# Linear attention and a mixture of experts: eight first tiles from four groups, and other work beside the first tiles' hidden parts

**Profile.** The page is one execution under the profiler, slowest core; times in us unless marked ns, Lnnn a source line. Parts: engine busy times, 40 slices in busy tenths (PEclk is TensorE's granted clock), DMA queues, the critical chain, the costliest instruction groups (busy, mean ns, idle before and its releaser), DMA issues.

```text
span 623.5 us, 14969 instructions
## 1 busy us (share of the span) xinstructions
PE 560.7 (90%) x4178; PEld 433.2 (69%) x4179; DVE 468.2 (75%) x1277; ACT 317.9 (51%) x560; POOL 184.1 (30%) x162
## 2 busy tenths in 40 slices
PE   6999999677844878999999999999999999998992
PEld 5777777576743655787777778777777877775771
DVE  6899996899998685767677776867767676776661
ACT  3998998364453233444544444544444454444440
POOL 4000000037787731122231313223131322313221
PEclk9999999767765898999999999999999999999998
DMA  7968713758848624223232322323222232223100
GB/s 307 380 232 302 275 53 138 228 182 289 285 154 277 240 45 90 36 54 53 50 49 44 53 43 49 52 51 51 53 43 43 53 50 35 37 36 43 18 10 1
DMA packets 30885, 69.93 MB, mean 112 GB/s; under 512 B 5248, under 2 KB 17280, under 8 KB 28672
## 3 DMA queue, kind: packets, MB, share of 16 engines
q1 hardware_dynamic: 17552, 52.16, 24.6%
q0 software_dynamic: 13296, 17.32, 15.8%
HBM read 41.26 MB, written 29.11 MB: 113 GB/s over the span
## 4 chain that ended last, share of the span: by engine, by line
PE 75%; DVE 8%; issue 6%; POOL 6%; DMA 3%; ACT 1%; DVEq 0%; SPq 0%; ACTq 0%; POOLq 0%
PE ps L1499 27%; PE ps L1518 19%; PE ps L1520 10%; POOL rows_by_expert L501 5%; PE ps L1347 4%; PE ps L1355 4%; PE ps L1365 4%; PE ps L1532 3%; PE ps L1327 2%; DMA out<-wkv_sb,meta 1%; DVE yv L1233 1%; DVE yv L1230 1%; PE ps L1343 1%; DMA x_ring<-x 1%; DVE w_split L785 0%
## 5 line engine op out<-in xcount | busy, mean ns | idle before, releaser
L1499 PE MATMUL ps<-zin,w_split 128*128 128x256 f16 (+1 forms) x1872 | 201.5, 266 | 3.8 <-issue 2.8
L520 POOL DMA_INDIRECT out<-wkv_sb,meta x71 | 110.6, 1558 | 287.1 <-ACT wkv_sb L713 268.2
L1499 PEld LDWEIGHTS ps<-zin,w_split 128*128 x1872 | 173.6, 99 | 27.9 <-issue 5.6
L1518 PE MATMUL ps<-w_split,hhi 128*128 x568 | 170.9, 379 | 2.6 <-DVE yv L1233 1.3
L692 ACT ACTIVATE hhi<-hx 128x512 f16<-128x512 f32 (+1 forms) x156 | 91.8, 592 | 128.4 <-DVE hx L1245 127.7
L1245 DVE SCALAR_TENSOR_TENSOR hx<-ps,l_scale,b_scaled 128x512 f32<-128x512 f32 (+1 forms) x156 | 105.8, 698 | 19.0 <-issue 9.6
L1520 PE MATMUL ps<-w_split,hlo 128*128 x568 | 113.0, 273 | 0.0
L501 POOL DMA_INDIRECT rows_by_expert<-rows,idx x64 | 66.7, 1041 | 143.7 <-ACT rows L626 124.5
L1252 DVE SCALAR_TENSOR_TENSOR hlo<-hx,hhi 128x512 f16<-128x512 f32 (+1 forms) x156 | 99.7, 639 | 6.5 <-ACT hhi L692 0.2
L1520 PEld LDWEIGHTS ps<-w_split,hlo 128*128 128x128 f16 x568 | 55.6, 98 | 61.0
L713 ACT ACTIVATE wkv_sb<-yv,meta 128x256 f32<-128x256 f32 x71 | 36.1, 508 | 92.7 <-DVE yv L1233 92.7
(11 more groups left out here) (190 smaller groups left out, 626.2 us busy)
## 6 DMA issues: line engine op xcount, KB each, us to landing
w_split<-w SPq DMA_DIRECT2D x14, 1024.0 KB, 8.6
rin<-rows_by_expert SPq DMA_DIRECT2D x32, 272.0 KB, 2.7
x_ring<-x SPq DMA_DIRECT2D x16, 512.0 KB
q_transposed<-qt_ring SPq DMA_DIRECT2D x8, 512.0 KB, 2.9
qt_ring<-q_transposed SPq DMA_DIRECT2D x8, 512.0 KB, 5.5
out<-x SPq DMA_DIRECT2D x8, 512.0 KB, 6.5
rows_by_expert<-pad_rows SPq DMA_DIRECT2D x9, 272.0 KB, 10.4
w_stage<-w SPq DMA_DIRECT2D x2, 1024.0 KB, 7.4
```

The costliest lines, as they stand in the source:

```text
L520: g.indirect_dma_start(out=out, out_offset=bass.IndirectOffsetOnAxis(ap=meta[:, u, h, E:E + 1], axis=0), in_=y[:, u % 2, h], in_offset=Non ...
L1499: ins = t.matmul(ps[:, k, h * TS:h * TS + W], w, zin[:, u % 2, zz, 0:W], start=(n == 0), stop=(n == 3 * CC - 1))
L1518: t.matmul(ps[:, 4 + h], hhi[u % 2][:, c, h * P:(h + 1) * P], both, start=(c == 0), stop=False)
```

**Timings so far.**

- median of 3 runs: 626.73 us (626.54 to 627.5)
- the profiled execution: 625.54 us, its span 623.5 us
- TensorE busy: 560.7 us, 90%
- TensorE weight loads: 433.2 us, 69%
- VectorE busy: 468.2 us, 75%
- ScalarE busy: 317.9 us, 51%
- GpSimd busy: 184.1 us, 30%
- mean granted TensorE clock: 0.941

**Reference program.**

```python
def _layernorm(x, axis=-1, eps=1e-05):
    m = jnp.mean(x, axis=axis, keepdims=True)
    v = jnp.var(x, axis=axis, keepdims=True)
    return (x - m) / jnp.sqrt(v + eps)
# x (1, 4096, 256); 8 heads of 32; 8 experts, hidden 1024, top 2
def _L0_attn_ref(x, Wq, bq, Wk, bk, Wv, bv):
    B, L, C = x.shape
    H = 8
    q, k, v = ((x @ W + b).reshape(B, L, H, C // H) for W, b in ((Wq, bq), (Wk, bk), (Wv, bv)))
    Q, K = jax.nn.elu(q) + 1.0, jax.nn.elu(k) + 1.0
    KV = jnp.einsum('nshd,nshv->nhdv', K, v / L)
    Z = 1.0 / (jnp.einsum('nlhd,nhd->nlh', Q, K.sum(axis=1)) + 1e-6)
    return (jnp.einsum('nlhd,nhdv,nlh->nlhv', Q, KV, Z) * L).reshape(B, L, C)
def _L0_ffn_ref(x, gate_w, w1, b1, w2, b2):
    xf = x.reshape(-1, 256)
    gate_probs = jax.nn.softmax(xf @ gate_w.T, axis=-1)
    topk_scores, topk_idx = jax.lax.top_k(gate_probs, 2)
    topk_scores = topk_scores / jnp.sum(topk_scores, axis=-1, keepdims=True)
    combine = jnp.zeros((xf.shape[0], 8)).at[jnp.arange(xf.shape[0])[:, None], topk_idx].set(topk_scores)
    h = jax.nn.relu(jnp.einsum('td,ehd->teh', xf, w1) + b1)
    expert_out = jnp.einsum('teh,edh->ted', h, w2) + b2
    return jnp.einsum('ted,te->td', expert_out, combine).reshape(x.shape)
x = x + _L0_attn_ref(_layernorm(x), Wq, bq, Wk, bk, Wv, bv)
x = x + _L0_ffn_ref(_layernorm(x), gate_w, w1, b1, w2, b2)
```

**Patch.** The first tables now cover eight tiles instead of four, from four groups instead of three, and eight slots are written out before the loop. The first two row loads are issued before the store of the last x2. ScalarE's exponential for the last but one group now comes ahead of the first splits, and both tiles 0 and 1 are split there. VectorE makes tile 1's low split right behind tile 0's, does the last half of the weights then, and puts tile 0's hidden parts between the steps of the last group's gate; the steps of tail_table stand between the hidden parts of tiles 1 to 3; the scale steps move into the last group's slot. The last group's ranks move on TensorE from before tile 1's turn into layer 1 of tile 1, and short runs of extra products (keep_warm) are added. The expert numbers of the seven single tiles are read in slots 5, 6 and 7 instead of all in slot 3. The scale of the last weight batch moves one group forward. Left out of the diff: the parameter head of staged, and hunks that only pass it or change sizes and slices.

```diff
@@ -60,11 +60,11 @@
             if number is None or lag <= number < n + lag:
                 back = -((u - lag) // turn)
                 f(i - back if back else i, (u - lag) % turn)
-    for k in range(4):
+    for k in range(head):
         slot(k // turn, k % turn, k)
         if k in then:
             then[k]()
-    with eng.Fori(4 // turn, alike // turn) as i:
+    with eng.Fori(head // turn, alike // turn) as i:
         for u in range(turn):
             slot(i, u)
     for k in range(alike // turn * turn, n + lags):
@@ -105,9 +105,9 @@
     BACK = 3
-    FIRST = 4
-    assert 2 * GT * P * BACK - E * (TS - 1) > (FIRST - 1) * TS and FIRST == RING
-    LAST_SCALE = NG - 3
+    FIRST, FIRST_GROUPS = 8, 4
+    assert 2 * GT * P * FIRST_GROUPS - E * (TS - 1) > (FIRST - 1) * TS and FIRST % RING == 0
+    LAST_SCALE = NG - 4
     SCATTERS = 16 * 2 * GT
     VW = D + 1
     NHC = HB * VW
...
@@ -399,26 +399,14 @@
             written_out(NG, [(load_x, 0), (store_q, 3)])
-            def store_x2(i, u):
-                sp.wait_ge(x2_done, 2 * i + u + 1)
-                sp.dma_start(out_v[dyn(2 * i + u)].rearrange("a p n -> p (a n)"),
-                             x2[:, u].rearrange("p j c -> p (j c)")).then_inc(x2_out[u], 16)
-            def load2(i, u):
-                if not early(2 * i + u, 2):
-                    load_x2(i, u)
-                if not early(2 * i + u, 1):
-                    load_q(i, u)
-            written_out(NG, [(load2, 0), (store_x2, 2)])
-            sp.wait_ge(first_tables, 1)
-            for k in range(BACK):
-                sp.wait_ge(scattered[k], SCATTERS)
-            sp.wait_ge(num_psum, GT * NG)
+            def first_loads():
+                sp.wait_ge(first_tables, 1)
+                for k in range(BACK):
+                    sp.wait_ge(scattered[k], SCATTERS * len(range(k, FIRST_GROUPS, BACK)))
+                sp.wait_ge(num_psum, GT * NG)
+                for k in range(2):
+                    load_rows(0, k)
             def load_rows(i, u):
                 j = RING * i + u
@@ -434,20 +422,40 @@
                 sp.dma_start(rin[:, u, 0:H].rearrange("p h r -> p (h r)"),
                              scratch[dyn(r, H * P)].rearrange("(p h) r -> p (h r)", p=P)).then_inc(rows_in[u], 16)
+            def store_x2(i, u):
+                sp.wait_ge(x2_done, 2 * i + u + 1)
+                if last_group(i, u):
+                    first_loads()
+                sp.dma_start(out_v[dyn(2 * i + u)].rearrange("a p n -> p (a n)"),
+                             x2[:, u].rearrange("p j c -> p (j c)")).then_inc(x2_out[u], 16)
+            def load2(i, u):
+                if not early(2 * i + u, 2):
+                    load_x2(i, u)
+                if not early(2 * i + u, 1):
+                    load_q(i, u)
+            written_out(NG, [(load2, 0), (store_x2, 2)])
             def padding():
                 sp.wait_ge(tab_steps, 1)
                 for e in range(E):
                     r = sp.value_load(pad_row[0:1, e:e + 1], min_val=0, max_val=E * CAP - TS)
                     sp.dma_start(scratch[dyn(r, TS)].rearrange("(p s) r -> p s r", p=P),
                                  pad[:].unsqueeze(1).broadcast_to([P, TS // P, ROW])).then_inc(pads_out, 16)
+            def others():
                 sp.wait_ge(tables, 1)
                 sp.wait_ge(spare_out, 16)
                 sp.wait_ge(pads_out, 16 * E)
                 for k in range(BACK):
                     sp.wait_ge(scattered[k], SCATTERS * len(range(k, NG, BACK)))
-            staged(sp, NT, [(load_rows, 0)], turn=RING, alike=PAIRS, then={FIRST - 1: padding})
+            staged(sp, NT, [(lambda i, u: None if early(RING * i + u, 2) else load_rows(i, u), 0)], turn=RING, alike=PAIRS,
+                   head=FIRST, then={RING - 1: padding, FIRST - 1: others})
         @block.gpsimd
...
@@ -660,11 +668,11 @@
             def first_split(i, u):
                 if last_group(i, u):
                     split_hi(0, 0)
-            def last_gap(i, u):
-                if last_group(i, u):
-                    zin_copy(0, 0)
-                gap(i, u)
+                    split_hi(0, 1)
+            def gap_in_time(i, u):
+                if not last_group(i, u):
+                    gap(i, u)
             def zin_copy(i, u):
                 j = RING * i + u
...
@@ -689,6 +697,9 @@
                             act.wait_ge(x2_out[m], 8 * NG)
                     elif k == 0:
                         act.wait_ge(l2_psum, j - 1)
+                    if k == 3 and early(j, 1):
+                        gap((NG - 1) // 2, (NG - 1) % 2)
                     a.activation(hhi[u % 2][:, 2 * k:2 * k + 2, 0:W], hx[:, k, :, 0:W], ACT.Relu).then_inc(hi_done, 1)
             def meta_copy(i, u):
@@ -713,19 +724,21 @@
                     a.activation(y[:, u % 2, h], yv[:, h], ACT.Copy,
                                  scale=meta[:, u, h].bitcast(F32)[:, dyn(e)]).then_inc(y_done, 1)
-            def not_first(f):
-                return lambda i, u: None if early(RING * i + u, 1) else f(i, u)
-            def singles():
+            def split_once(i, u):
+                if not early(RING * i + u, 2):
+                    split_hi(i, u)
+            def singles(tiles):
                 act.wait_ge(tables, 1)
-                for j in range(PAIRS, NT):
-                    expert_of(act, "act", j)
+                for j in tiles:
+                    expert_of(act, "act", PAIRS + j)
             act.wait_ge(first_tables, 1)
-            staged(act, NT, [(not_first(split_hi), 0), (hi_part, 1), (not_first(zin_copy), 0), (meta_copy, 0), (weigh, 2)],
-                   turn=RING, alike=PAIRS, second=[(split_hi, 0), (zin_copy, 0), (hi_part, 1), (meta_copy, 0)],
-                   then={FIRST - 1: singles})
+            staged(act, NT, [(split_once, 0), (hi_part, 1), (zin_copy, 0), (meta_copy, 0), (weigh, 2)],
+                   turn=RING, alike=PAIRS, second=[(zin_copy, 0), (hi_part, 1), (meta_copy, 0)], head=FIRST,
+                   then={FIRST - 3: lambda: singles(range(2)), FIRST - 2: lambda: singles(range(2, 4)),
+                         FIRST - 1: lambda: singles(range(4, SINGLES))})
         @block.vector
...
@@ -1080,12 +1093,16 @@
                 def beside(k):
-                    if attend and g == BACK + 1:
+                    if attend and g == FIRST_GROUPS + 1:
                         first_step(k)
                     if attend and g == LAST_SCALE and k < 5:
                         w_scale(w, NG + 1, k)
+                    if attend and g == NG - 1:
+                        if k == 0:
+                            dve.wait_ge(wscale, NB)
+                        scale_step(k)
                     if not attend:
-                        scale_step(k)
+                        first_hidden(k)
                 if attend:
@@ -1205,20 +1222,24 @@
                     low_half(NW - 2)
             def last_row_numbers():
-                dve.wait_ge(wscale, NB)
+                split_lo(0, 1)
+                low_half(NW - 1)
                 slot2(NG // 2, 0, attend=False)
                 tail_table(0)
-                low_half(NW - 1)
-            def tables_head():
-                for k in range(1, 21):
-                    tail_table(k)
-            def tables_tail():
-                for k in range(21, 28):
-                    tail_table(k)
-                dve.wait_ge(tab_steps, tail_count[0])
-                v.memset(htmp[:], 0.0).then_inc(tables, 1)
+            def beside_hidden(j, n):
+                if j == 1:
+                    tail_table(2 * n + 1)
+                    tail_table(2 * n + 2)
+                elif j == 2:
+                    tail_table(17 + n)
+                elif j == 3 and n < 3:
+                    tail_table(25 + n)
+                elif j == 3 and n == 3:
+                    dve.wait_ge(tab_steps, tail_count[0])
+                    v.memset(htmp[:], 0.0).then_inc(tables, 1)
             def y_part(i, u, h, e):
                 j = RING * i + u
...
@@ -1252,22 +1273,64 @@
                     v.scalar_tensor_tensor(hlo[:, u % 2, 2 * k:2 * k + 2, 0:W], hx[:, k, :, 0:W], 0.0,
                                            hhi[u % 2][:, 2 * k:2 * k + 2, 0:W], ALU.max, ALU.subtract).then_inc(lo_done, 1)
-                if early(j, 1):
+                return scaled, lo_part
+            first_parts = []
+            def first_hidden(k):
+                if k == 0:
                     dve.wait_ge(wlo, NW)
                     dve.wait_ge(z2_done, GT * NG)
                     for m in range(2):
                         dve.wait_ge(x2_out[m], 8 * NG)
-                elif not early(j, 2):
+                    first_parts.extend(hidden_parts(0, 0))
+                    return
+                scaled, lo_part = first_parts
+                if k == 1:
+                    scaled(0)
+                elif k == 3:
+                    scaled(1)
+                elif k == 5:
```

(74 more changed lines are left out.)

**Effect.** The kernel now needs 1.7% less time.

| | before | after |
|---|---|---|
| median | 626.63 us (625.25 to 627.5, 4 runs) | 615.82 us (615.11 to 617.58, 4 runs) |
| the profiled execution | 625.54 us, span 623.5 us | 617.58 us, span 615.8 us |
| mean granted TensorE clock | 0.941 | 0.954 |

The ratio is 0.9834, 95% interval 0.9805 to 0.9862: 10.8 us less by the medians, against a forecast of 615.7. A second set of runs of the same kernel gave 616.67 us and 0.9845 (0.9821 to 0.9869).

What follows compares the result with a forecast made beforehand. TensorE was taken to set the time from about 249 us, so only an earlier turn of tile 4 could gain: 12.5 us sooner, less about 1.5 us for expert loads, net 11: 626.7 - 11 = 615.7 us, range 612 to 620.

Steps and rivals of the forecast that it cites:

- Layer 1 of tile 0 at about 199, 6 us sooner: Tile 1 split right behind tile 0, so tile 0's first layer follows logits and two turns, at about 199 instead of 204.98.
- VectorE's wait of 1.86 us for the exponential: Before tile 0's first layer: VectorE was to stop waiting 1.86 us for the exponential.
- The losses between layer 1 of tile 0 and the turn of tile 4: From 204.98 to 248.64: 32.7 us of full-clock work in 43.66 us, some 11 us lost to splits, expert loads and clock.
- the stop of 2.83 us: Before tile 4's turn in the old kernel: TensorE loses 2.83 us to the expert loads of the single tiles.
- the layer of 7.08 us: Tile 3's first layer before the change: 7.08 us against 5.24, about 1.8 us lost to the lower clock.
- the 1.8 us lost there: First layers of tiles 0 and 1 before the change: 12.26 us for 96 products, about 1.8 us lost to the lower clock.
- VectorE as the limit behind, 2.5 us of gap: VectorE limits two slots: gate steps among hidden parts and sixteen table steps beside tile 1 hold tile 2's copy, some 2.5 us.
- The turn of tile 4 at 236, 12.5 us sooner: Start of TensorE's steady run: tile 4's turn comes at about 236 instead of 248.64, moving the end by as much.
- Given back later, 1.5 us: After tile 4's turn: the expert loads come back in three small portions, costing about 1.5 us.
- The slow side: Late last-group ranks make scatters, pads and later tiles' loads stall TensorE over 11 us: about 629 us, chance of slower 0.03.

**Why the prediction was right.**

The time was met (615.7 forecast, 615.82 measured), and the mechanism held: VectorE's work moved out of TensorE's way lets the steady run of tiles begin sooner. That the number fits to 0.1 us is luck: several terms of the sum were mis-sized and cancelled.

**The main cause.** Tile after tile at 10.89 us, TensorE sets the time once the first tiles are through. With the change that steady run begins sooner because VectorE's work that stood in blocks ahead of the first tiles' splits (the last gate with the low half of the last weights, and 27 table steps) now lies behind tile 1's split or between hidden parts. TensorE waited 9.1 us for splits before and 1.0 us after, and 3.0 us for copies to zin that it had not waited for. Counted from the last turn of x2, the turn of tile 4 comes after 46.2 us instead of 61.3, and that of tile 9 after 104.9 instead of 115.7: 10.8 us.

**The pieces.** Undone one at a time, they are worth, at tile 9: the first tiles' order 4.1 us (with tile 1's splits behind the last gate and the low half of the weights again, tile 0's hidden parts behind the gate and the ranks ahead of tile 1's turn, the kernel took 619.77 us), the table steps between hidden parts 4.1 us (back in two blocks, 620.44 us), the single tiles' numbers in three portions 1.5 us (read in one piece, 617.58 us) and the extra products 1.5 us (617.49 us without them). Eight first tiles from four groups, put alone into the kernel before, gave 1.0 us (625.54 us, ratio 0.9979); they are what permits the tables to come late. These are not parts that must sum to 10.8 us. The extra products depend on the early start: where tile 0 was put back late the granted clock was 0.50 again from 196 to 204 us in spite of them. And three moves were never undone: the exponential ahead of the first split, the first row loads ahead of the store of x2, and the scale steps in the last group's slot.

**Layer 1 of tile 0 at about 199, 6 us sooner: right, a bit small.** It began at 199.88, with an x2 turn that came 2.9 us later; counted from that turn it is 8.0 us sooner. The forecast left the last logits at their 3.56 us, and they took 1.93. VectorE's wait of 1.86 us for the exponential is gone, as forecast; in the run with the first tiles' order put back, where the exponential kept its new place, the turns of tiles 0 and 1 still came 1.8 us sooner than before.

**The losses between layer 1 of tile 0 and the turn of tile 4: two counted wrongly.** The forecast put 32.7 us of full-clock work there, with three turns, and 4.5 us of waiting for splits. Only two turns lie between these marks, and 5.5 of the 9.1 us of waiting (0.94 and 4.58) come ahead of them, so it is 32.3 us of work and 3.5 us of waiting. The total of 43.66 us is measured and stands, and so do the stop of 2.83 us and the layer of 7.08 us.

**The extra products: missing from the sum.** Before the change the granted clock was 0.50 from 184 to 208 us. With the four products behind the last turn of x2 it was 1.00 from 194 to 196 us; it fell again from 196, to 0.50 from 198 to 200, and stood at 1.00 from 202. Busy time by stretch with the extra products, and in the last line without them (PE, PEld, DVE, ACT, POOL, then granted clock, DMA share, GB/s):

```profile
194.00:196.00 2.00, 1.51 (x18) 1.52 (x18) 1.93 (x18) 0.83 (x2) 1.39 (x3) 1.00 1.01 381
198.00:200.00 2.00, 1.70 (x10) 0.77 (x9) 1.99 (x3) 2.00 (x6) 1.70 (x2) 0.50 0.88 277
```

```profile
194.00:196.00 2.00, 2.00 (x11) 2.00 (x11) 1.79 (x9) 1.01 (x2) 1.47 (x2) 0.50 0.90 362
```

The 96 products of layer 1 of tiles 0 and 1 took 11.2 us (199.88 to 211.09, with the ranks in them) instead of 12.26. The prediction named the 1.8 us lost there and did not say who would win it back; against the kernel without them 1.0 us was won there, and 0.6 us more up to the start of layer 1. The Trainium skill ("TensorE: Matmul & The Clock Gate", Part 1) says that the throttled state is the default and that activity releases it; the trace agrees, since with products that nobody reads the clock was at 1.00 for the last logits, and without them at 0.50.

**VectorE as the limit behind, 2.5 us of gap: right in kind, too large for tile 2.** The forecast had the last gate's steps among tile 0's hidden parts and sixteen table steps beside tile 1 hold back the copy for tile 2. TensorE waited 1.07 us for it, 0.70 for tile 3's and 1.19 for tile 4's. The sixteen table steps alone cost nothing there: with the first tiles' order put back and these steps in place, TensorE did not wait for tile 2's copy. This is how the steps stand among the hidden parts after the change (timeline of VectorE, L1266 and L1273 the hidden parts, L757 the gate's and table's steps):

```profile
215.40 0.67 DVE L1273 SCALAR_TENSOR_TENSOR hlo<-hx,hhi 128x512 f16<-128x512 f32 x1
216.00 0.21 DVE L757 TENSOR_TENSOR ends<-low,counts 1x64 f32<-1x64 f32 x1
216.25 0.21 DVE L757 TENSOR_REDUCE ends<-ends 1x8 f32<-1x64 f32 x1
216.44 0.75 DVE L1266 SCALAR_TENSOR_TENSOR hx<-ps,l_scale,b_scaled 128x512 f32<-128x512 f32 x1
217.11 0.15 DVE L757 TENSOR_SCALAR ends<-ends 1x8 f32<-1x8 f32 x1
```

**The turn of tile 4 at 236, 12.5 us sooner: met at 236.29, by cancelling.** From the last x2 turn the gain is 15.1 us, 2.6 more than forecast (1.5 of it the extra products), and that turn itself came 2.9 us later, which the prediction had at its old place. Of the 2.9 us, 1.8 belong to that one execution: the granted clock was 0.50 from 14 to 16 us, in code that the change leaves alone, and the second turn of the first pass began at 21.90 instead of 20.09; a second profile of the same kernel has no such fall and its x2 turn at 188.35. The remaining 1.1 us showed in all profiles with the first tables made one group later (0.6 to 1.6 us against the one profile of before). The tables are not shown to be its cause, which stays open: 0.8 us of it stand already at the second group's turn of x2 (128.03 in the second profile, 127.27 before), ahead of the first tables.

**Given back later, 1.5 us: the step that was too small.** It was 4.3 us between the turns of tiles 4 and 9. The slot behind the turn of tile 4 took 12.71 us instead of 10.89; with the 27 table steps put back in two blocks it took 10.89, so the 1.8 us come from table steps among the hidden parts. The prediction counted those beside tile 1 only and put those beside tiles 2 and 3 at nothing; the run took out all three together. VectorE's four scaling steps of tile 3, the first of its steps on the results of layer 1, span 4.51 us with table steps among them and 3.31 without. The slots behind the turns of tiles 6 to 8 lost 2.45 us to reading the single tiles' numbers, where 1.5 was forecast. That the reads themselves were the old stop of 2.83 us, and not a wait for tables, held: seven read behind one another with everything ready stopped TensorE for 2.76 us.

**The slow side**, ranks so late that scatters and pads stall TensorE, did not happen: the ranks ran at 209.49, inside layer 1 of tile 1, and the turns of tiles 2 and 3 waited for no DMA.

In the end the errors were +2.6 us up to tile 4 and -2.8 us behind it, so from the last x2 turn on the gain is 10.8 us where 11 was forecast. The later x2 turn, which the forecast did not have, took 2.9 us of that between the two profiled executions (625.54 and 617.58 us, 8.0 us apart). The medians are 10.8 us apart, and 9.8 in the second set of runs: the profiled execution of before was 1.1 us faster than its median and that of the change 1.8 us slower. So the agreement to 0.1 us owes something to the cancelling terms and something to which executions were taken.

**What to carry to other kernels.**

Small steps of an engine that is the limit of nothing still decide when a pipeline fills: put between the instructions that the next engine waits for, 27 table steps cost 4.1 us less than in two blocks (620.44 us with the blocks put back). Look past the slot in which they are moved, since they come out as smaller waits of later ones (1.8 us behind the turn of tile 4 here). Anchor a comparison of two traces at the last common point ahead of the change; here a fall of the clock in untouched code alone moved everything by 1.8 us.

**What the hardware showed that was not expected.**

- Reading a number from an on-chip table into TensorE's registers costs about 0.39 us each when seven are read in a row (an estimate: the stop of 2.76 us over seven).
- The clock can fall behind such a stop or not. Behind 2.76 us layer 1 took 6.75 us instead of 5.4, with the granted clock at 0.50 from 278 to 280 us, and behind 2.83 us it took 7.08; behind 2.75 us, in the kernel before with eight first tiles alone, it took 5.49 with the clock at 1.00. The seven numbers cost 4.3 us with the fall, 3.6 without it, and 2.45 in portions of two, two and three.
- The clock raised by the extra products did not hold: with TensorE busy 1.46 and 1.70 us in the two stretches of 2 us from 196, the granted clock was 0.85 and then 0.50.
- The granted clock can fall early in the first pass in one execution and not in the next of the same kernel, at a cost of 1.8 us.
